# Graph layers with segment sums: constants added by VectorE in the node stage, comparisons beside layer 0, deeper rings in the row stage

**Profile.** The page is one execution under the profiler, slowest core; times in us unless marked ns, Lnnn a source line. Parts: engine busy times, 40 slices in busy tenths (PEclk is TensorE's granted clock), DMA queues, the critical chain, the costliest instruction groups (busy, mean ns, idle before and its releaser), DMA issues. The chain is left out here.

```text
span 2243.3 us, 36842 instructions
## 1 busy us (share of the span) xinstructions
PE 1743.7 (78%) x9170; PEld 1442.8 (64%) x9170; DVE 1523.9 (68%) x4925; ACT 1038.7 (46%) x2746; POOL 1248.9 (56%) x1333
## 2 busy tenths in 40 slices
PE   2748788778555596998889655539999999999994
PEld 1326666667433475777667554537888888888884
DVE  2966767666478555775567666658788887777773
ACT  0004444444256732669046555535455555555552
POOL 0016777666467677667576354447776555445412
PEclk9978889898855699999999888869999999999997
DMA  2945666656554376875689556656676766777753
GB/s 65 326 159 175 199 200 203 195 189 198 151 120 107 94 201 131 97 86 155 200 93 95 68 178 185 192 167 215 215 230 227 229 223 182 177 195 188 188 182 98
DMA packets 203864, 380.14 MB, mean 169 GB/s; under 512 B 54892, under 2 KB 138910, under 8 KB 202570
## 3 DMA queue, kind: packets, MB, share of 16 engines
q0 software_dynamic: 65600, 127.71, 28.6%
q1 hardware_dynamic: 135786, 199.92, 28.3%
q10 hardware_dynamic: 2368, 51.20, 7.1%
HBM read 237.76 MB, written 196.67 MB: 194 GB/s over the span
## 5 line engine op out<-in xcount | busy, mean ns | idle before, releaser
L1494 PE MATMUL banks<-upd,wt 128*128 128x256 f32 x1568 | 373.1, 381 | 0.0
L1494 PEld LDWEIGHTS banks<-upd,wt 128*128 128x128 f32 x1568 | 300.0, 191 | 44.0 <-issue 0.3
L1421 POOL DMA_INDIRECT out<-big,first_dst x100 | 159.8, 1598 | 225.2 <-issue 129.3
L996 POOL DMA_INDIRECT own_rows<-projected,pidx x200 | 189.0, 945 | 106.9 <-PE banks L1070 45.0
L904 POOL DMA_INDIRECT meta<-node_table,gidx x200 | 198.2, 991 | 70.3 <-issue 60.6
L1433 ACT ACTIVATE h_m<-h_m,nmr_m,rstd_m 128x256 f32<-128x256 f32 x392 | 202.5, 593 | 0.4 <-DVE nmr_m L1575 0.4
L1580 DVE TENSOR_TENSOR xs<-banks,xs 128x512 f32<-128x512 f32 x196 | 134.5, 686 | 98.5 <-PE banks L1494 98.5
L1018 ACT ACTIVATE big<-summed_l 128x256 f32 (+1 forms) x200 | 81.5, 409 | 242.2 <-DVE summed_l L1115 242.2
L1061 PE MATMUL banks<-big,wt 128*128 (+1 forms) x800 | 191.1, 381 | 0.0
L1049 PE MATMUL banks<-wt,big 128*128 128x256 f32 x800 | 180.2, 385 | 12.9 <-DVE own_rows L1101 12.9
L720 PE MATMUL banks<-wt,hT 128*128 128x256 f32 x800 | 186.2, 386 | 0.0
(11 more groups left out here) (260 smaller groups left out, 4083.1 us busy)
## 6 DMA issues: line engine op xcount, KB each, us to landing
xs<-out SPq DMA_DIRECT2D x98, 512.0 KB
out<-xs SPq DMA_DIRECT2D x98, 512.0 KB, 3.3
out<-in_x ACTq DMA_DIRECT2D x50, 520.0 KB
projected<-own_rows SPq DMA_DIRECT2D x100, 256.0 KB, 3.9
out<-in_x ACTq DMA_DIRECT2D x24, 1000.0 KB
rows_f<-sorted_edges SPq DMA_DIRECT2D x50, 256.0 KB
summed_l<-dst_row SPq DMA_DIRECT2D x50, 256.0 KB
xrow<-sorted_edges SPq DMA_DIRECT2D x50, 256.0 KB, 3.6
```

Of the source, the lines that this page charges most:

```text
L996: g.indirect_dma_start(out=rows[:, 2 * q + u, :], out_offset=None, in_=m.projected, in_offset=bass.IndirectOffsetOnAxis(ap=m.pidx[:, 2 * c ...
L1421: g.indirect_dma_start(out=m.out, out_offset=bass.IndirectOffsetOnAxis(ap=m.first_dst[:, t:t + 1], axis=0), in_=rows[:, t, :], in_offset=N ...
L1494: last = pe.matmul(ps[:, 2 + b, n * D:n * D + D], hT[:, c % 2, 2 * b + n, kh * P:kh * P + P], m.upd[:, kh, :], start=False, stop=True, ski ...
```

**Starting point.**

| what | value |
|---|---|
| time, median of 3 | 2250.31 us (2248.34 to 2251.4) |
| the profiled execution: its own time, its span | 2244.99 us, 2243.3 us |
| TensorE's granted clock over the span, mean | 0.897 of full speed |
| PE, DVE, ACT, POOL busy | 1743.7, 1523.9, 1038.7, 1248.9 us |
| matmul of the constants (L1491), 128x512 bf16, x196 | 382 ns each |
| products of the node rows (L1494), x1568 | 373.1 us busy |
| comparisons (L1125), one tile, by width 128, 256, 384, 512 | 354, 475, 620, 743 ns, and 82 ns each to read the sum |
| look-ups of POOL (L904), x200 | 991 ns each |
| last group's scatters: POOL's wait before the last eight, the next group's wait | 34.80 us, 3.99 us |

**Computes.**

```python
h = jnp.maximum(_layernorm(x, axis=-1), 0.0)
for l in range(3):                                   # _L0_gnn_ref
    xi, xj = h[src], h[dst]
    e = relu((xj - xi) @ thetas[l].T + xi @ phis[l].T)
    agg = segment_max(e, src, num_segments=N)        # 0 where a node has no edge
    mu, var = agg.mean(axis=0), agg.var(axis=0)
    h = relu((agg - mu) * rsqrt(var + 1e-5) * gammas[l] + betas[l])
x = x + h
h = jnp.maximum(_layernorm(x, axis=-1), 0.0)         # _L1_gnn_ref
m = clifford_linear(h[src] * r[edge_type], msg_w, msg_b) * gate * norm
h_agg = segment_sum(m, dst, num_segments=N)
x = x + clifford_linear(h + h_agg, upd_w, upd_b)
```

**Change tried.** In the node stage the constant of the second PSUM bank (turn half b = 1) is no longer laid in by a matmul on TensorE; VectorE adds it to the loaded rows instead. The scatter of a message tile waits for the turns that this tile needs, not for those of its group. The comparisons that give `first_dst` move from the two runs of `layers` into `rank_and_layer0`, two tiles a chunk, after `place_edges`, with 25 loads of the keys where there were 50. In `last_rows` the ring of loaded rows has eight slots in place of four and is filled five steps ahead in place of three, and each of the two PSUM rings has three banks in place of two. `cb` is held once and read twice over.

```diff
@@ -181,7 +181,7 @@
-        m.need = sb("need", [1, GROUPS], I32)
+        m.need = sb("need", [1, TILES], I32)
@@ -214,9 +214,10 @@
-        m.cb = sb("cb", [P, 2, D], F32)
+        m.cb = sb("cb", [P, D], F32)
...
+        m.cbb = sb("cbb", [P, D], F32)
@@ -243,8 +244,8 @@
-    tops = m.big[0:1, 9600:9600 + 4 * GROUPS].rearrange("p (w g) -> p w g", w=4)
-    topi = m.big[0:1, 9800:9800 + GROUPS].bitcast(I32)
+    tops = m.big[0:1, 9600:9600 + 4 * TILES].rearrange("p (w t) -> p w t", w=4)
+    topi = m.big[0:1, 10100:10100 + TILES].bitcast(I32)
@@ -328,7 +329,7 @@
-            chain(v.tensor_reduce(tops[:, 0, :], ps[0:1, 7, 0:TILES].rearrange("p (g u) -> p g u", u=GT), mybir.AxisListType.X, ALU.max))
+            chain(v.tensor_copy(tops[:, 0, :], ps[0:1, 7, 0:TILES]))
@@ -526,6 +527,12 @@
+    ends = sb("ends_r", [P, 2, GW], F32)
+    junk_e = sb("junk_e", [P, (GT + 1) * GT // 2 * P], BF16)
+    first_to = sb("first_to", [P, GW], BF16)
+    before = sb("before_r", [P, TILES], F32)
+    ends_in = [sem(f"ends_in{q}") for q in range(2)]
+    compared = Signal(sem("compared"), 3)
@@ -546,7 +553,14 @@
-            staged(sp, CHUNKS, SLOTS, (0, load_keys))
+            def load_ends(c, q, turn):
+                if q % 2 == 0:
+                    sp.wait_ge(compared.sem, compared.free(c, 3))
+                    sp.dma_start(ends[:, q // 2, :], bass.AP(tensor=m.dst_row.tensor, offset=c * CW, ap=[[0, P], [1, GW]]))\
+                      .then_inc(ends_in[q // 2], 16)
+            staged(sp, CHUNKS, SLOTS, (0, load_keys), (0, load_ends))
@@ -580,6 +594,9 @@
+            v.sem_inc(compared.sem, compared.ahead)
+            v.memset(first_to[:, 0:GW - P], 1.0)
+            chain(v.tensor_copy(first_to[:, GW - P:GW], m.earlier[:, 0, 0:P]))
@@ -637,8 +654,23 @@
-            staged(v, CHUNKS, SLOTS, (0, finish), (1, count_equal), (2, statistics), (2, scales), (1, place_edges),
-                   chain=chain, counts=(0, 0, 1, 1, 0))
+            def first_in_group(c, q, turn):
+                v.wait_ge(ends_in[q // 2], (turn + 1) * 16)
+                v.wait_ge(compared.sem, compared.free(c, 2))
+                settle(v, m)
+                for u in (2 * (q % 2), 2 * (q % 2) + 1):
+                    t = c * 2 + u % 2
+                    to = u * (u + 1) // 2 * P
+                    last = v.scalar_tensor_tensor(junk_e[:, to:to + u * P + P], ends[:, q // 2, 0:u * P + P], m.numbers[:, bass.ds(t, 1), 1],
+                                                  first_to[:, GW - P - u * P:GW], ALU.is_equal, ALU.mult, accum_out=before[:, bass.ds(t, 1)])
+                last.then_inc(compared.sem, 1)
+            staged(v, CHUNKS, SLOTS, (0, finish), (1, count_equal), (2, statistics), (2, scales), (1, place_edges), (0, first_in_group),
+                   chain=chain, counts=(0, 0, 1, 1, 0, 0))
+            v.wait_ge(compared.sem, compared.done(CHUNKS - 1))
+            chain(v.tensor_scalar(before[:, :], before[:, :], 0.0, float(2 * N), ALU.is_gt, ALU.mult))
+            chain(v.tensor_tensor(m.first_dst[:, :], before[:, :], m.numbers[:, :, 1], ALU.add))
@@ -927,13 +959,7 @@
-    keys = summed[:, :, :, :].rearrange("p q h e -> p q (h e)")
-    junk_k = maxima[:, :, :, :].rearrange("p q h e -> p (q h e)").bitcast(BF16)
-    first_to = junk[:, 0, :, :].rearrange("p h e -> p (h e)")
-    before = sb("before_l", [P, TILES], F32)
-    keys_in = [[sem(f"keys_in{l}_{q}") for q in range(2)] for l in by_layer]
...
-    compared = [Signal(sem(f"compared{l}"), 3) for l in by_layer]
@@ -964,15 +990,7 @@
-                def load_keys(c, q, turn):
-                    if q % 2 == 0:
-                        ahead_of = (q + 2 * n) % GT
-                        sp.wait_ge(compared[n].sem, compared[n].free(c, 3))
-                        sp.dma_start(keys[:, q // 2, :], bass.AP(tensor=m.dst_row.tensor, offset=c * P + (n * CHUNKS - ahead_of) * P,
-                                                                 ap=[[0, P], [1, GW]])).then_inc(keys_in[n][q // 2], 16)
-                staged(sp, CHUNKS, SLOTS, (2, load_keys), (0, store))
+                staged(sp, CHUNKS, SLOTS, (0, store))
@@ -1082,11 +1100,6 @@
-                v.sem_inc(compared[n].sem, compared[n].ahead)
-                if n > 0:
-                    v.wait_ge(squared[n - 1].sem, squared[n - 1].done(CHUNKS - 1))
-                v.memset(first_to[:, 0:GW - P], 1.0)
-                chain(v.tensor_copy(first_to[:, GW - P:GW], m.earlier[:, 0, 0:P]))
@@ -1115,22 +1128,7 @@
-                def first_in_group(c, q, turn):
-                    k, u = q // 2, (q + 2 * n) % GT
-                    to = u * (u + 1) // 2 * P
-                    v.wait_ge(keys_in[n][k], (turn + 1) * 16)
-                    v.wait_ge(compared[n].sem, compared[n].free(c, 3))
-                    settle(v, m)
-                    v.scalar_tensor_tensor(junk_k[:, to:to + u * P + P], keys[:, k, 0:u * P + P], m.numbers[:, bass.ds(c + n * CHUNKS, 1), 1],
-                                           first_to[:, GW - P - u * P:GW], ALU.is_equal, ALU.mult,
-                                           accum_out=before[:, bass.ds(c + n * CHUNKS, 1)]).then_inc(compared[n].sem, 1)
-                staged(v, CHUNKS, SLOTS, (0, first_in_group), (0, copy_rows))
-                v.wait_ge(compared[n].sem, compared[n].done(CHUNKS - 1))
-                if n == L - 2:
-                    chain(v.tensor_scalar(before[:, :], before[:, :], 0.0, float(2 * N), ALU.is_gt, ALU.mult))
-                    v.tensor_tensor(m.first_dst[:, :], before[:, :], m.numbers[:, :, 1], ALU.add)
+                staged(v, CHUNKS, SLOTS, (0, copy_rows))
@@ -1142,13 +1140,21 @@
+def twice_over(t):
+    row = t[:, :]
+    return bass.AP(tensor=row.tensor, offset=row.offset, ap=[row.ap[0], [0, 2], row.ap[1]])
...
-    xrow = sb("xrow", [P, LD, 2, D], F32)
+    XL = 8
+    PS = 3
+    xrow = m.same[:, :].bitcast(F32)[:, 0:XL * 2 * D].rearrange("p (q u k) -> p q u k", q=XL, u=2)
@@ -1165,7 +1171,7 @@
-    loaded = [sem(f"loaded{q}") for q in range(LD)]
+    loaded = [sem(f"loaded{q}") for q in range(XL)]
@@ -1173,17 +1179,17 @@
-                if c >= LD:
-                    sp.wait_ge(x2_ready, c - LD + 1)
-                sp.dma_start(xrow[:, c % LD, :, :], m.sorted[c * CW:c * CW + CW, C_X:C_X + D].rearrange("(u p) w -> p u w", p=P))\
-                  .then_inc(loaded[c % LD], 16)
+                if c >= XL:
+                    sp.wait_ge(x2_ready, c - XL + 1)
+                sp.dma_start(xrow[:, c % XL, :, :], m.sorted[c * CW:c * CW + CW, C_X:C_X + D].rearrange("(u p) w -> p u w", p=P))\
+                  .then_inc(loaded[c % XL], 16)
...
-            steps(CHUNKS, (3, load), (0, store))
+            steps(CHUNKS, (5, load), (0, store))
@@ -1237,20 +1243,20 @@
-                if c >= 2:
-                    pe.wait_ge(x2_ready, c - 1)
-                q = c % 2
+                if c >= PS:
+                    pe.wait_ge(x2_ready, c - PS + 1)
+                q = c % PS
...
-                pe.matmul(ps[:, 2 + q, :].rearrange("p (u k) -> p u k", u=2), m.pick[:, :], twice, start=True, stop=True)
+                pe.matmul(ps[:, PS + q, :].rearrange("p (u k) -> p u k", u=2), m.pick[:, :], twice, start=True, stop=True)
...
-                        last = pe.matmul(ps[:, 2 + q, u * D + h * P:u * D + h * P + P], m.feat[:, h, at:at + P], m.ident[:, :],
+                        last = pe.matmul(ps[:, PS + q, u * D + h * P:u * D + h * P + P], m.feat[:, h, at:at + P], m.ident[:, :],
@@ -1262,8 +1268,8 @@
             v.wait_ge(c_ps, 1)
-            for n in range(2):
-                last = v.tensor_copy(m.cb[:, n, :], ps[:, 6, 0:D])
+            v.tensor_copy(m.cb[:, :], ps[:, 6, 0:D])
+            v.tensor_tensor(m.cbb[:, :], ps[:, 6, 0:D], m.updb[:, :], ALU.add)
             v.tensor_scalar(rest[:, 0, 0, :], ps[:, 6, 0:D], -1.0, None, ALU.mult)
@@ -1280,14 +1286,14 @@
                 v.wait_ge(x_ps, c + 1)
-                v.wait_ge(loaded[c % LD], (c // LD + 1) * 16)
+                v.wait_ge(loaded[c % XL], (c // XL + 1) * 16)
                 if c >= XS:
...
                     v.wait_ge(scattered[c % LD], c // LD * 32)
-                x = xrow[:, c % LD, :, :]
-                chain(v.tensor_tensor(x2[:, c % XS, :, :], ps[:, c % 2, :].rearrange("p (u k) -> p u k", u=2), x, ALU.add))
-                v.tensor_tensor(base[:, c % LD, :, :], ps[:, 2 + c % 2, :].rearrange("p (u k) -> p u k", u=2), x, ALU.add).then_inc(x2_ready, 1)
+                x = xrow[:, c % XL, :, :]
+                chain(v.tensor_tensor(x2[:, c % XS, :, :], ps[:, c % PS, :].rearrange("p (u k) -> p u k", u=2), x, ALU.add))
+                v.tensor_tensor(base[:, c % LD, :, :], ps[:, PS + c % PS, :].rearrange("p (u k) -> p u k", u=2), x, ALU.add).then_inc(x2_ready, 1)
                 for u in range(2):
@@ -1348,7 +1354,7 @@
-    row_ready, stats_ready, dve_own = sem("row_ready"), sem("stats_ready"), sem("dve_own")
```

(21 more changed lines are left out.)

**Outcome.** Change in run time: -1.3%.

The changed kernel took 2220.61 us (median of 4, 2218.02 to 2222.44), the kernel before 2250.86 us beside it (median of 4). The ratio is 0.9865, with a 95% interval of 0.9851 to 0.988: faster by 1.35%. The profiled execution of the changed kernel took 2220.21 us with a span of 2218.5 us, 24.8 us under the span of before. That profile of before was one of its quicker executions (2244.99 us), so the spans differ by less than the medians.

The account below looks back on a forecast made before the run. The prediction took four stages with four different limits, TensorE in the node stage. Its terms, node -10, end -4, layers -10, layer 0 +25 and last_rows -13, sum to -12 us: 2238 us, between 2210 and 2264 us.

Parts of the forecast that it names:

- last_rows, counted at -13 us: Stage last_rows, 4.0 us a chunk: loads five ahead end VectorE's 48.1 us wait for loads; -13 us.
- a second loop: In last_rows: ScalarE's normalising before the next features, TensorE's transposes at clock 0.87, then VectorE; stays, nearly as long.
- The comparisons in layer 0, counted at +25 us: Layer 0: two comparisons a chunk, about 1.26 us; half of the 63 us added comes through, +25 us.
- the worst case: The forecast's way to a slower kernel, near 2262 us, in which layer 0 pays the whole +31 us of its loop.
- The layers, counted at -10 us: Layers: the 66.6 us wait of first comparisons for keys goes; GpSimd's look-ups beside them hide part; -10 us.
- The node stage, counted at -10 us and -4 us: Node stage: half the constants' matmuls leave TensorE for VectorE additions, -10 us; scatters waiting tile by tile shorten the end, -4 us.
- The strongest way to the other side: Layer 0 pays +31 us, last_rows stays at 4.0 us a chunk, VectorE's queue eats the node stage's gain; near 2262 us.

**Why the prediction was right in its direction and wrong in its size.**

The forecast was 2238 us, 12 us faster; the kernel took 2220.61 us, 30 us faster. The time lay within the range (2210 to 2264), and faster was the likeliest case, but the gain was two and a half times as large as forecast.

**The main cause of the gain is the lead of the loads in the node-row stage, last_rows.** With eight slots and loads five steps ahead as the only edit, the kernel before went to a ratio of 0.9881 (0.9858 to 0.9905) of its time; with all of the change but that lead it was at 0.9979 (0.9968 to 0.999). The stage went from 220.1 to 186.6 us. Before, each load was issued behind a store that waits for the same turn's normalised rows, and its data were let through some 3.8 us later; VectorE waited 48.1 us for them, and for none after the change.

**last_rows, counted at -13 us, measured -33.5 us: the step that failed.** The forecast said that a second loop (ScalarE's normalising before the next features, TensorE's transposes, VectorE) would remain "nearly as long" as the loads' 4.0 us a chunk; -13 us over 50 chunks leaves it about 7.45 us for two. The loop does remain: VectorE's only wait left there is 35.6 us for TensorE. But it was priced with the transposes as they ran in the old stage, at a granted clock of 0.87, and it is that long only where TensorE runs at the lower of its two levels (1.2 GHz of 1.2 and 2.4). With the loads early, two chunks took 8.05 us in a stretch at a granted clock of 0.50, with four transposes in 1.12 us, and 6.56 us at 1.00, with the four in 0.66 us. Over the 25 pairs of chunks 6.56 us instead of 7.97 is 35 us; the stage gained 33.5.

The clock was not a given of the stage. Its mean over last_rows was 0.80 before and 0.93 after, and with the lead taken back alone 0.79, at 220.6 us. Before, TensorE sat idle for 2.9 to 3.4 us ahead of every second chunk; with the loads early its waits were 1.2 to 1.9 us. The clock alone would have won little: in the kernel before, two chunks at a granted clock of 1.00 still took 7.90 us, held by the load. How much of the 33.5 us needs the faster clock no run shows exactly, since none changed the clock alone; three kernels with the same lead, whose clock over the stage stayed at 0.85 to 0.86, took 195.3 to 195.4 us and gained 25 us. The Trainium skill, page "TensorE: Matmul & The Clock Gate", section "HAM oscillation — how this bites in real kernels", describes a matmul kernel in which each wait for data drops the clock, so that the next block starts cold. This case's trace agrees in direction, with 0.80 over the stage while VectorE waited for loads and 0.93 after.

**The PSUM rings.** The forecast gave the third bank nothing, and rightly: with two banks again and all else changed the ratio was 0.9856 (0.9827 to 0.9884), against 0.9865, and the stage took 188.1 us. TensorE waits there for ScalarE's features, not for a free bank.

**The comparisons in layer 0, counted at +25 us, measured +41 us in the profiled pair.** The mechanism was right. The idle time of VectorE (117.0 us) was not room for them, because it lies in front of the gather's landing and they stood behind it: after the change the idle time was still 116.0 us, and the scatter's wait for edge values had gone from 25.7 to 68.7 us. Moved ahead of the statistics, into the wait for the gather, they cost 12 us instead (layer 0 at 442.7 against 430.4 us), and the kernel took 2202.0 us. The size was too small: I let half of their 63 us (50 chunks of 1.26) through, less a little for slack. The profiles of four kernels with the changed layer 0 show 462.0 to 471.4 us, against 430.4 to 431.8 in three with the old one, so +30 to +41 us; the sum should have had the +31 us that stood only in the worst case.

**The layers, counted at -10 us, measured -18.9 us.** In the first of them the products became 8.1 us shorter (95.9 to 87.8 us from first to last), but the look-ups of GpSimd end after them, as forecast, and the layer gained 5.7 us. In the second they became 8.3 us shorter and nothing hid it; GpSimd's waits for the stored rows fell too, over both layers from 24.1 to 10.1 us, and that layer gained 13.2 us. This term was sized too small: I let the look-ups hide about half of both layers' gain, and they hid little of it in one. I also took 66.6 us for all of VectorE's wait for keys; that is the wait of the comparisons of width 384, and all of them together waited 87.1 us. With the comparisons back in the layers these took 521.6 us.

**The node stage, counted at -10 us and -4 us, measured -9.7 and -4.0 us.** Half of the constants' 31 us on the chain is 16 us. Some of it went into idle time of TensorE beside a fuller VectorE (37.24 us of 40 where it was 34.28): TensorE was busy 39.58 us of 40 instead of 39.79, an estimate of 4 us over the stage. Where the rest went is not shown. With the constants back on TensorE the stage took 717.5 us instead of 707.7. The end is 4 us shorter in every kernel whose scatters wait tile by tile (25.4 to 25.6 against 29.6 and 29.7 us).

**The strongest way to the other side** was half right: layer 0 did pay its whole loop. It failed because last_rows did not keep its 4.0 us a chunk, and because VectorE's fuller queue did not eat the node stage's gain. Its own terms (+31, nothing from last_rows and the node stage, -10 from the layers, -4 from the end) add up to 2267 us, and not to the 2262 us that were named.

Taken together, the move of the comparisons cost +41 - 19 = +22 us in the profiled pair, and with the comparisons back in the layers the kernel was at 2208.94 us, 12 us faster than the changed kernel. The change was faster in spite of this part. That the forecast had the direction right owed something to luck: its two largest terms, layer 0 and last_rows, were both too small, on opposite sides.

**What to carry to other kernels.**

When a stage runs below its engines' busy time, write down both loops that could set it, and price the second one at both levels of TensorE's clock (here 8.05 and 6.56 us for two chunks): a wait that is removed can take the slow transposes with it. Work put on an engine with idle time is free only on the side of the wait where it can overlap: find the event that ends the idle time, and put the new work in front of it, not behind. Even there it had a price here, in the scatters that ran beside it. A load issued in order behind a store inherits the store's wait; issuing it more steps ahead, with the slots for it, did the most here for the least code.

**What the runs showed of the hardware that was not expected.**

With early loads last_rows took one of two lengths, whether the PSUM rings had two banks or three: 186.6 to 189.6 us in three profiles whose later windows show a granted clock of 1.00 (mean of the stage 0.90 to 0.93), and 195.3 to 195.4 us in three whose windows show 0.91 to 0.96 (mean 0.85 to 0.86). The pace at the full clock was the same in both, 6.57 us for two chunks; in the longer ones the lower level came back three times and stretched one chunk by 1.5 us each time (5.43 us for 3.94), and it lasted longer near the start of the stage. In one of them it held from 1299 to 1316 us while TensorE's waits were only 0.7 to 0.85 us. Which of the two a run falls into, and why the lower level holds there, is open. I had expected the clock to be a given of the stage, not a result of how its waits fall.

The two chips differ: the kernel before took 2250.29 us (median of 13) on one and 2239.08 us (median of 11) on the other, and its layers with only the loads changed took 507.9 us there against 518.3 us here. Comparisons across them were made by ratios for that reason.

GpSimd's scatters took 1073 ns each in layer 0 with the comparisons in the gather's wait, and 991 to 994 ns in every other kernel. There 41 of them ran beside one of VectorE's comparisons and took 1197 ns on average, and the other 59 took 987 ns. In the changed kernel one of the 100 ran beside a comparison, for 1226 ns, and the other 99 took 991 ns, though VectorE's statistics ran beside many of them.
